# A graph and mixture-of-experts kernel: expert outputs summed in DRAM by accumulating scatters

## The edit

The two DRAM tensors y0 and y1 go. In their place sum0 and sum1 hold the residual rows, stored ahead of the expert stages, and 256 spare rows for empty slots. `route` also stores the gates in DRAM, and gives each slot the index of its gate. In `experts`, GpSimd gathers each block's 128 gates by index, VectorE multiplies the block's output rows by them, and the scatter adds the rows to those in DRAM. In the second layer a node occurs in two blocks, and each scatter waits until the one before it has landed. The loop over blocks on GpSimd is written out, and the copies of the index columns by VectorE are gone. The stage behind m0 loads x_sb from sum0 and no longer adds. The last stage is a copy from sum1 to the output, from DRAM to DRAM, on two queues.

```diff
@@ -106,8 +106,9 @@
         tok0 = dram("tok0", [N_NODES, D])
         tok1 = dram("tok1", [N_NODES, D])
 
-        y0 = dram("y0", [1 + N_NODES + 2 * S, D])
-        y1 = dram("y1", [1 + 2 * N_NODES + 2 * S, D])
+        sum0 = dram("sum0", [N_NODES + 2 * S, D])
+        sum1 = dram("sum1", [N_NODES + 2 * S, D])
+        gate_rows = dram("gate_rows", [2 * N_NODES, 1])
 
 
         n_rows = sb(top, "n_rows", [128, T, D])
...
@@ -133,8 +134,9 @@
         logits = sb(top, "logits", [P, T, X])
         gate_b = sb(top, "gate_b", [P, X])
         gate = sb(top, "gate", [P, 2, T])
-        from_i = sb(top, "from_i", [S, NB1 + 2], I32)
+        from_i = sb(top, "from_i", [S, NB1], I32)
         to_i = sb(top, "to_i", [S, NB1], I32)
+        gate_i = sb(top, "gate_i", [S, NB1], I32)
         block_e = sb(top, "block_e", [1, NB1], I32)
         stats = sb(top, "stats", [P, G, 6])
         mean_var = sb(top, "mean_var", [P, G, 2])
...
@@ -1155,8 +1164,13 @@
                 sp.dma_start(w1[:], L0_ffn_W1.rearrange("(k p) d -> p k d", p=128)).then_inc(s_w3, 16)
                 sp.dma_start(wg[:], L0_ffn_Wg.rearrange("(k p) d -> p k d", p=128)).then_inc(s_w3, 16)
                 sp.dma_start(gate_b[:], L0_ffn_bg.partition_broadcast(P)).then_inc(s_w3, 16)
+                for n, rows in enumerate((sum0, sum1)):
+                    sp.dma_start(rows[N_NODES:N_NODES + 2 * S], x[0:2 * S]).then_inc(s_base[n], 16)
                 with sp.Fori(0, NG) as i:
                     sp.wait_ge(s_kept3, i + 1)
+                    for a, b in HALVES:
+                        sp.dma_start(rows_of_tiles(sum0[0:N_NODES])[a:b, bass.ds(i * G, G), :], x_sb[a:b, bass.ds(i * G, G), :])\
+                          .then_inc(s_base[0], 16)
                     for a, b in HALVES:
                         sp.dma_start(rows_of_tiles(tok0)[a:b, bass.ds(i * G, G), :], n_sb[a:b, bass.ds(i * G, G), :])\
                           .then_inc(s_tok[0], 16)
...
@@ -1368,7 +1384,15 @@
                 b_of = sb(st, name + "b_of", [1, n_blocks, X])
                 be_f = sb(st, name + "be_f", [1, n_blocks])
                 psN = ps(st, name + "psN", [128, 512])
+                psG = ps(st, name + "psG", [128, 512])
+                gate_t = sb(st, name + "gate_t", [picks * T, P])
                 block = st.enter_context(nc.Block())
+
+                @block.sync
+                def _(sp):
+                    sp.wait_ge(s_gkept, 1)
+                    sp.dma_start(gate_rows[0:picks * N_NODES].rearrange("(n p) a -> n (p a)", p=P), gate_t[:]).then_inc(s_gst, 16)
+                    sp.wait_ge(s_gst, 16)
 
...
@@ -1381,13 +1405,17 @@
                                        allow_small_or_imprecise_dtypes=True).then_inc(s_iota, 1)
                     nc.gpsimd.iota(t_num[:], pattern=[[T, picks], [1, T]], base=0, channel_multiplier=0,
                                    allow_small_or_imprecise_dtypes=True).then_inc(s_iota, 1)
-                    nc.gpsimd.iota(spare[:], pattern=[[0, n_blocks // 2], [S, 2]], base=1 + picks * N_NODES, channel_multiplier=1,
+                    nc.gpsimd.iota(spare[:], pattern=[[0, n_blocks // 2], [S, 2]], base=N_NODES, channel_multiplier=1,
                                    allow_small_or_imprecise_dtypes=True).then_inc(s_iota, 1)
+                    for s in done:
+                        pool.sem_clear(s)
...
                 @block.scalar
                 def _(act):
                     act.wait_ge(s_pick, 1)
                     nc.scalar.activation(prob[:], work[:], ACT.Exp).then_inc(s_pick, 1)
+                    act.wait_ge(s_gturn, 1)
+                    nc.scalar.activation(gate_t[:], psG[0:picks * T, 0:P], ACT.Copy).then_inc(s_gkept, 1)
...
@@ -1414,6 +1442,9 @@
                     nc.tensor.matmul(psN[0:P, 0:T * X], before[0:P, 0:P], both[:].rearrange("p t e -> p (t e)"), start=True, stop=True)
                     nc.tensor.matmul(psN[0:P, T * X:2 * T * X], ones[0:P, 0:P], both[:].rearrange("p t e -> p (t e)"),
                                      start=True, stop=True).then_inc(s_cum, 1)
+                    pe.wait_ge(s_gates, 1)
+                    nc.tensor.transpose(psG[0:picks * T, 0:P], gate[:, 0:picks, :].rearrange("p k t -> p (k t)"), ident[0:P, 0:P])\
+                      .then_inc(s_gturn, 1)
 
...
@@ -1508,18 +1539,19 @@
                     link(nc.vector.scalar_tensor_tensor(goal[:], psM[0:S, n_blocks:2 * n_blocks], float(P), goal[:], ALU.mult, ALU.add))
                     link(nc.vector.tensor_scalar(mark[:], goal[:], 0.0, None, ALU.is_equal))
                     link(nc.vector.tensor_tensor(goal_f[:], mark[:], spare[:], ALU.mult))
-                    link(nc.vector.tensor_tensor(goal_f[:], goal_f[:], goal[:], ALU.add))
-                    link(nc.vector.tensor_copy(to_i[:, 0:n_blocks], goal_f[:]))
                     link(nc.vector.tensor_scalar(goal[:], goal[:], -1.0, 0.0, ALU.add, ALU.max))
+                    link(nc.vector.tensor_copy(gate_i[:, 0:n_blocks], goal[:]))
                     if picks == 2:
                         link(nc.vector.tensor_scalar(mark[:], goal[:], float(N_NODES), None, ALU.is_ge))
                         link(nc.vector.scalar_tensor_tensor(goal[:], mark[:], -float(N_NODES), goal[:], ALU.mult, ALU.add))
+                    link(nc.vector.tensor_tensor(goal_f[:], goal_f[:], goal[:], ALU.add))
+                    link(nc.vector.tensor_copy(to_i[:, 0:n_blocks], goal_f[:]))
                     link(nc.vector.tensor_copy(from_i[:, 0:n_blocks], goal[:]))
 
 
 
 
-        def experts(name, n_blocks, tok, s_tok, y, W1, W2, b2, own_w1):
...
@@ -1533,8 +1565,7 @@
                 w2 = [sb(st, f"{name}w2_{n}", [128, KC, D]) for n in range(2)]
                 b2r = [sb(st, f"{name}b2_{n}", [S, D]) for n in range(2)]
                 xr = [sb(st, f"{name}xr_{n}", [S, D]) for n in range(2)]
-                from_s = [sb(st, f"{name}from_{n}", [S, 1], I32) for n in range(2)]
-                to_s = [sb(st, f"{name}to_{n}", [S, 1], I32) for n in range(2)]
+                gate_s = [sb(st, f"{name}gate_{n}", [S, 1]) for n in range(2)]
                 xT = [sb(st, f"{name}xT_{n}", [128, KD, S]) for n in range(2)]
                 hT = [sb(st, f"{name}hT_{n}", [128, KC, S]) for n in range(2)]
                 yr = [sb(st, f"{name}yr_{n}", [S, D]) for n in range(2)]
...
@@ -1580,34 +1611,39 @@
 
                 @block.gpsimd
                 def _(pool):
-                    def load_rows(t, s):
-                        b = t * 2 + s
-                        pool.wait_ge(s_from, b + 1)
+                    def load_rows(b):
+
                         pool.wait_ge(s_tr, b + 1)
-                        pool.sem_inc(carrier, 1)
-                        nc.gpsimd.indirect_dma_start(out=xr[s][:], out_offset=None, in_=tok,
-                                                     in_offset=bass.IndirectOffsetOnAxis(ap=from_s[s][:, 0:1], axis=0))\
-                          .then_inc(s_x0[s], 16)
-
-                    def store_rows(t, s):
-                        b = t * 2 + s
-                        pool.wait_ge(s_ye, b + 3)
-                        pool.sem_inc(carrier, 1)
-                        nc.gpsimd.indirect_dma_start(out=y, out_offset=bass.IndirectOffsetOnAxis(ap=to_s[s][:, 0:1], axis=0),
-                                                     in_=yr[s][:], in_offset=None).then_inc(s_yst[s], 16)
+                        nc.gpsimd.indirect_dma_start(out=xr[b % 2][:], out_offset=None, in_=tok,
+                                                     in_offset=bass.IndirectOffsetOnAxis(ap=from_i[:, b:b + 1], axis=0))\
+                          .then_inc(s_x0[b % 2], 16)
+
+                    def load_gates(b):
+
+                        nc.gpsimd.indirect_dma_start(out=gate_s[b % 2][:], out_offset=None, in_=gate_rows[0:(2 if own_w1 else 1) * N_NODES],
+                                                     in_offset=bass.IndirectOffsetOnAxis(ap=gate_i[:, b:b + 1], axis=0))\
+                          .then_inc(s_gate[b % 2], 16)
+
+                    def add_rows(b):
+
+                        pool.wait_ge(s_yg, b + 1)
+                        if b:
+                            pool.wait_ge(s_yst[(b - 1) % 2], 16 * ((b - 1) // 2 + 1))
+                        nc.gpsimd.indirect_dma_start(out=total, out_offset=bass.IndirectOffsetOnAxis(ap=to_i[:, b:b + 1], axis=0),
+                                                     in_=yr[b % 2][:], in_offset=None, compute_op=ALU.add).then_inc(s_yst[b % 2], 16)
 
                     pool.wait_ge(s_tok, 32 * NG)
-
                     for b in range(3):
-                        load_rows(b // 2, b % 2)
-                    with pool.Fori(0, turns - 2) as t:
-                        load_rows(t + 1, 1)
-                        store_rows(t, 0)
-                        load_rows(t + 2, 0)
-                        store_rows(t, 1)
-                    load_rows(turns - 1, 1)
-                    for b in range(n_blocks - 4, n_blocks):
```

(151 more changed lines are left out.)

## The program it belongs to

```python
x = x + _L0_gnn_ref(...)
x = x + _L0_ffn_ref(_layernorm(x), ...)    # each node: its best expert of 8, times that expert's probability
x = x + _L1_gnn_ref(...)
x = x + _L1_ffn_ref(_layernorm(x), ...)    # each node: its two best experts of 8

# L0_ffn
H = gelu(xf @ W1 + b1);  probs = softmax(H @ Wg + bg);  assign = argmax(probs)
for e in range(8):
    y = H @ Wd[e] + bd[e]
    out = out + where(assign == e, probs[:, e:e + 1] * y, 0.0)

# L1_ffn
probs = softmax(xt @ Wr + br);  top_p, top_idx = top_k(probs, 2);  weights = top_p / top_p.sum(-1)
h = gelu(einsum('end,edh->enh', xn * ln_g + ln_b, W1) + b1)      # hidden size 1024
y = einsum('enh,ehd->end', h, W2) + b2
out = (weights[:, :, None] * take(y, top_idx)).sum(axis=1)
```

## Where the time went without the edit

| what | value |
|---|---|
| median of 3 runs | 2437.07 us (2418.62 to 2442.54) |
| the profiled execution: time, span | 2438.53 us, 2436.8 us |
| busy: TensorE, VectorE, ScalarE, GpSimd | 75%, 52%, 37%, 43% |
| output rows y, second layer: scatters, issue to landing | 56, 6.9 us |
| output rows y, first layer: scatters, issue to landing | 32, 6.0 us |
| bytes moved by DMA | 433.07 MB |

### One profiled run, no edit

How to read it: one execution, slowest core, us unless ns; L and a number is a source line. 1 busy time by engine, 2 the same in 40 slices (tenths; PEclk the granted TensorE clock), 3 DMA queues, 4 the chain that set the end, 5 groups by cost and what they waited for, 6 DMA issues and landing times. The chain is left out here.

```text
span 2436.8 us, 39616 instructions
## 1 busy us (share of the span) xinstructions
PE 1828.3 (75%) x12106; PEld 1545.3 (63%) x12107; DVE 1262.0 (52%) x2762; ACT 900.9 (37%) x1903; POOL 1040.3 (43%) x1087
## 2 busy tenths in 40 slices
PE   5519987888854886799902888888767579999991
PEld 4416765666643564799902776777546479999990
DVE  6419977677756432111147877777657731212113
ACT  4316755555521443343414222222201343334340
POOL 1657777777703000222207777777640012222220
PEclk9859977887775887899955988899978589999995
DMA  4387655555451100565646766666620179999997
GB/s 117 107 181 175 170 152 152 152 155 153 137 118 52 32 21 1 166 206 192 203 133 206 232 225 224 222 226 222 209 65 0 53 251 334 337 336 339 345 328 179
DMA packets 265648, 433.07 MB, mean 178 GB/s; under 512 B 36041, under 2 KB 206605, under 8 KB 265437
## 3 DMA queue, kind: packets, MB, share of 16 engines
q1 hardware_dynamic: 206281, 292.35, 37.3%
q0 software_dynamic: 52896, 136.33, 19.2%
q10 hardware_dynamic: 6388, 3.39, 0.7%
HBM read 340.57 MB, written 91.37 MB: 177 GB/s over the span
## 5 line engine op out<-in xcount | busy, mean ns | idle before, releaser
L777 POOL DMA_INDIRECT qr<-q_rows,src_t x405 | 395.4, 976 | 141.3 <-issue 120.7
L1862 POOL DMA_INDIRECT fr<-f_rows,src_i x381 | 360.2, 945 | 168.0 <-issue 113.3
L1882 PE MATMUL psP<-f_part,onehot 125*128 125x256 bf16 x2925 | 364.1, 289 | 77.7 <-DVE onehot L1908 77.4
L1882 PEld LDWEIGHTS psP<-f_part,onehot 125*128 125x128 bf16 x2925 | 300.4, 104 | 134.7 <-DVE onehot L1908 86.3
L861 PE MATMUL psK<-kp,oh_k 126*128 x1680 | 285.1, 327 | 88.8 <-DVE qr L929 55.3
L861 PEld LDWEIGHTS psK<-kp,oh_k 126*128 126x128 bf16 x1680 | 190.2, 113 | 179.7 <-issue 103.5
L1920 DVE SCALAR_TENSOR_TENSOR psA<-psA,same,fr 128x256 f32<-128x256 f32 x420 | 206.6, 492 | 92.1 <-DMA fr<-f_rows,src_i 61.6
L1990 ACT ACTIVATE acc<-psA 128x1280 f32<-128x1280 f32 x84 | 103.9, 1237 | 328.4 <-DVEq L1923 318.5
L1622 ACT ACTIVATE m1hT<-m1psH,m1par 128x128 f32<-128x128 f32 x448 | 127.7, 368 | 250.8 <-PE m1psH L1642 250.8
L1642 PEld LDWEIGHTS m1psH<-m1xT,m1w 128*128 128x128 f32 x1792 | 210.1, 193 | 2.8
L1642 PE MATMUL m1psH<-m1xT,m1w 128*128 128x128 f32 x1792 | 210.2, 276 | 0.0
(11 more groups left out here) (471 smaller groups left out, 2649.6 us busy)
## 6 DMA issues: line engine op xcount, KB each, us to landing
m1w<-in_L_ffn_W_dram SPq DMA_DIRECT2D x112, 1024.0 KB
run_rows<-acc SPq DMA_DIRECT2D x84, 640.0 KB, 3.7
m0w<-in_L_ffn_Wd_dram SPq DMA_DIRECT2D x32, 1024.0 KB, 5.5
loc<-locals_ SPq DMA_DIRECT2D x85, 157.5 KB
ea<-in_edge_attr_dram SPq DMA_DIRECT2D x84, 140.0 KB
yt<-y SPq DMA_DIRECT2D x15, 560.0 KB
m1b<-in_L_ffn_b_dram SPq DMA_DIRECT2D x56, 128.0 KB
qr<-q_rows,src_t POOLq DMA_INDIRECT x420
```

The lines of the kernel that those rows point to most:

```text
L777: nc.gpsimd.indirect_dma_start(out=qr[:, n % GQ, u, :], out_offset=None, in_=q_rows, in_offset=bass.IndirectOffsetOnAxis(ap=src_t[:, n, u: ...
L1862: nc.gpsimd.indirect_dma_start(out=fr[:, n % GI, u, :], out_offset=None, in_=f_rows, in_offset=bass.IndirectOffsetOnAxis(ap=src_i[:, n * G ...
L1882: last = nc.tensor.matmul(psP[:, k % 2, 0:D], onehot[:, k % 2, t, :], f_part[:, c, t, :], start=(t == 0 and c == 0), stop=(t == T - 1 and ...
```

## Timing with the edit

New time over old: 1.0068, so slower.

The kernel with the change takes 2448.43 us (median of 18 runs, 2441.14 to 2458.59) against 2433.81 us of the kernel before (18 runs in the same rounds). The ratio is 1.0068, with a 95% interval of 1.0049 to 1.0088: slower by some 0.7%, or 15 us. The two profiled executions have spans of 2447.6 and 2436.8 us and show where 10.8 us of it lie.

The account below looks back on a forecast made before the run. It took TensorE to bound the second expert stage, with DMA engines nearly full, and serial scatters to exceed its period: 2437 - 19 - 8 + 3 + 45 + 6 = 2464 us, range 2405 to 2510 us.

Parts of the forecast that it names:

- the serial chain of scatters: Both expert stages: each scatter waits until the one before has landed; 45 us more in the second, 6 us in the first.
- slower by over 1%: Whole kernel: the outcome given a chance of 0.45, against 0.27 for within 1% and 0.28 for faster by over 1%.
- the copy at the end: Last stage: 3.2 MB from DRAM to DRAM at some 200 GB/s, 18 to 22 us, replacing 39.7 us of work.
- the forecast of the second expert stage: Second expert stage: 8.1 us per block against the 7.28 us of TensorE, 0.8 x 56 = 45 us more.
- The way to the other side: Expert stages: accumulating scatter lands as early as a plain one, chain stays hidden behind TensorE, time falls to about 2411 us.
- The size of the chain: Second expert stage: plain landing of 6.9 us plus 1.2 us for accumulating, 8.1 us against 7.28 us.
- The first expert stage: First expert stage: 7.3 us per scatter against 7.12 us, 0.2 x 32 = 6 us more.
- Full DMA engines: Second expert stage: DMA share 0.95; the accumulating scatter also reads its destination on full engines, part of the 1.2 us more.
- The end: Last stage: loads of y1, multiply-adds and stores, 39.7 us, give way to a copy; 19 us taken off.
- The stage behind the first experts: After the first experts: 25 adds leave a VectorE chain, some of that turns into waiting for loads; 8 us taken off.
- The added stores: Stores of the residual that the change adds: perhaps 3 us more.

## Looking back

### Why the prediction was right in sign and where its terms were off

The prediction named the serial chain of scatters as the reason for a loss that outweighs two gains, and that was what happened: +50.6 us in the second expert stage against -28.7 us at the end and -7.9 us between the expert stages. It put the time at 2464 us, a loss of 27 us, and 2448.43 us came, a loss of 15 us: within 1%, where it had given slower by over 1% the best chance. The largest error in its sum is the copy at the end, which it made 7.8 us too dear; the forecast of the second expert stage came out near by two errors that cancelled.

- **Main cause.** Each scatter waits for the landing of the one before, and in the second expert stage a landing (7.4 us) and the 0.8 us to the next issue are longer than TensorE's 7.28 us per block. A block takes 8.20 us. With every second block adding into another tensor, so that this wait goes, the kernel took 2429.24 us in place of 2448.43 us, at 7.86 us per block. (The kernels with two tensors left the odd blocks' part out of the output; what it costs to add it in, no run shows.)
- **The second limit right behind it,** which the prediction did not have. GpSimd issues the gather of the next x rows behind the scatter and the new gather of gates, and without the serial wait TensorE then waited 36.9 us for those rows, 9.5 us of it in one wait ahead of the first scatter. Only with that gather issued earlier as well did the period return to 7.31 us, and the time to 2399.29 us. Of the 0.89 us per block that both edits together remove, 0.34 us came with the first and 0.55 us with the second.
- **The way to the other side.** The prediction held that a scatter which lands as early as a plain one would leave the chain hidden, and the time would fall to about 2411 us (its own terms give 2413). With the adding dropped, which leaves the sum out of the output, and the wait kept, the landing was the plain one's 6.9 us, and still a block took 7.76 us and the kernel 2420.93 us. Two things were missing from that step: the 0.8 us from a landing to the next issue, and the late gather, for with the wait gone too a block of plain scatters still took 7.65 us.
- **The size of the chain.** The estimate was 8.1 us, as 6.9 us of a plain landing and 1.2 us for the adding. It came out at 8.20 us, but from other parts: the adding lengthened the landing by only 0.5 us (with the adding dropped and the wait kept, 6.9 us landing and 7.76 us per block), and 0.8 us lie between a landing and the next issue, a term the prediction left out. The two errors cancelled by luck: 45 us forecast, 50.6 us measured. Nor is 0.5 us a fixed price of adding: without the serial wait the landings were 8.2 us with adding and 6.8 us without.
- **The first expert stage.** 6 us were forecast and 0.8 us measured. Its scatters land after 5.9 us there, about as the plain ones had (6.0 us); the 1.2 us added to them were the mis-sized term.
- **Full DMA engines.** The prediction gave them as the reason for a later landing. They weren't the limit of the stage: with alternating destinations and the earlier gather of x rows the kernel (2399.29 us) moves the same data at a DMA share of 1.02 and 332 GB/s without holding TensorE up. Nor does the landing follow the share: it was 7.7 us there, and 8.3 us at a share of 0.82 where the serial wait stayed and only the gather came earlier.
- **The end.** 19 us of gain were forecast, and the last stage became 26.8 us shorter (39.7 to 12.9 us). The mis-sized term is the copy, put at 18 to 22 us for a rate of some 200 GB/s: its halves of 1560 KB landed 10.0 and 11.0 us after their issue, about 290 GB/s for 3.2 MB.
- **The stage behind the first experts.** -8 us were forecast and -7.7 us measured.
- **The added stores.** 3 us were forecast. The stretch with the second layer's was 0.8 us shorter than before, and the one with the first layer's 4.0 us shorter, so no cost of them shows.

The wait itself can't simply be left out. The Trainium skill, page DMA: Bandwidth & Descriptors, section Rules for kernel authors, says that an accumulating DMA reads its destination and writes it later, that a write which lands in between is lost, and that one has to wait for the earlier DMA's semaphore. No run here shows such a loss, since the kernels that waited less wrote to two tensors.

### What to carry to other kernels

When scatters into one tensor must wait for each other, compare landing time plus the time from landing to the next issue with the period of the loop, and take the landing in the very stage, under its load: here 5.9 + 0.8 us hid behind 7.12 us in one stage and 7.4 + 0.8 us did not behind 7.28 us in the next. Several totals take such a chain apart, if their sum at the end is cheap, which was not measured here. A queue that issues in order ties everything behind the slowest item to it: after each relief look for what waits next on that queue, and expect that two near limits must go together.

A DMA share near 1 is no proof of a limit: here one of 0.94 stood beside 296 GB/s and a block of 8.20 us, and one of 1.02 beside 332 GB/s and a block of 7.31 us.

### What the runs showed of the hardware

- An accumulating scatter of 128 rows of 1 KB took GpSimd 1.60 us to issue and a plain one 0.98 us, while in the second expert stage it landed 0.5 us later where each waited for the one before (7.4 against 6.9 us), and 1.4 us later where it didn't (8.2 against 6.8 us).
- Issuing the gather of x rows earlier, with all else the same, made the kernel 30 us faster where scatters into two tensors in turn had no serial wait (2429.24 to 2399.29 us) and 60 us slower where each scatter waited for the one before (2448.43 to 2508.76 us).
- The same accumulating scatter landed after 7.7 us at a DMA share of 1.02 and after 8.3 us at one of 0.82. With two weight loads of 1 MB issued in the 4 us behind it (44 scatters of the kernel with the earlier gather and the wait) it landed after 9.0 us in the mean, and with none (36 scatters of the changed kernel) after 7.4 us.
- A copy from DRAM to DRAM of 3.2 MB, on two queues and written as rows of 5 KB, landed within 11.0 us of its issue.
